# Groups from a quarter's two halves in turn, and three of four window sums returned through SBUF

**Profile.** The page is one execution under the profiler, slowest core; times in us unless marked ns, Lnnn a source line. Parts: engine busy times, 40 slices in busy tenths (PEclk is TensorE's granted clock), DMA queues, the critical chain, the costliest instruction groups (busy, mean ns, idle before and its releaser), DMA issues. The chain is left out here.

```text
span 5301.3 us, 118273 instructions
## 1 busy us (share of the span) xinstructions
PE 4543.1 (86%) x29424; PEld 3660.2 (69%) x29424; DVE 2923.1 (55%) x8277; ACT 1786.1 (34%) x3641; POOL 3233.3 (61%) x3577
## 2 busy tenths in 40 slices
PE   7799999987999999888999999206999999569953
PEld 6677777767777777686777777105888898444433
DVE  3345544533444545434545544576777676765577
ACT  2222222222222222232222222464444444223367
POOL 1488888842888888616888888115888888000034
PEclk9999999999999999999999999657999999889965
DMA  7788888878778778697878888577999999550257
GB/s 264 226 186 186 186 185 187 186 196 281 153 156 156 155 156 155 130 313 176 156 156 155 156 156 156 158 278 183 195 193 193 192 193 183 165 197 0 90 198 277
DMA packets 722928, 962.64 MB, mean 182 GB/s; under 512 B 98375, under 2 KB 602758, under 8 KB 722854
## 3 DMA queue, kind: packets, MB, share of 16 engines
q0 software_dynamic: 315568, 455.80, 44.6%
q1 hardware_dynamic: 403910, 504.85, 31.9%
q10 hardware_dynamic: 3376, 1.12, 0.1%
HBM read 580.16 MB, written 381.22 MB: 181 GB/s over the span
## 5 line engine op out<-in xcount | busy, mean ns | idle before, releaser
L742 POOL DMA_DIRECT2D sums<-window_sums_m x1176 | 1081.7, 1409 | 148.2 <-issue 82.6
L674 POOL DMA_INDIRECT gathered_m<-sums,numbers_m x784 | 785.1, 1001 | 259.4 <-issue 246.1
L1090 ACT COPY window_sums_m<-ps_sum_m 128x512 f32<-128x512 f32 x588 | 315.7, 589 | 1407.4 <-PE ps_sum_m L1031 1397.8
L1017 PE MATMUL ps_turn_m<-target_row_m,windows_m 128*128 128x128 f32 x4704 | 624.4, 276 | 0.0
L973 PE MATMUL ps_msg_m<-Wm2n_sb,hidden_m 128*128 128x128 f32 x4704 | 579.5, 276 | 2.7 <-issue 2.7
L1017 PEld LDWEIGHTS ps_turn_m<-target_row_m,windows_m 128*128 128x128 f32 x4704 | 575.7, 193 | 0.0
L1031 PE MATMUL ps_sum_m<-messages_m,spread_m 128*128 128x128 f32 x4704 | 573.6, 275 | 2.4 <-DVE messages_m L1145 2.4
L1133 DVE TENSOR_SCALAR hidden_m<-ps_hidden_m,bm_col 128x512 f32<-128x512 f32 x294 | 220.9, 751 | 604.1 <-PE ps_hidden_m L963 604.1
L1145 DVE TENSOR_TENSOR messages_m<-ps_msg_m,bm2n_all 128x512 f32<-128x512 f32 x294 | 203.3, 691 | 635.5 <-PE ps_msg_m L973 635.5
L959 PE MATMUL ps_hidden_m<-turned_m,Wm_sb 128*128 128x512 f32 x1176 | 553.3, 593 | 0.0
L963 PE MATMUL ps_hidden_m<-turned_m,Wm_sb 128*128 128x512 f32 x1176 | 552.6, 592 | 0.0
(11 more groups left out here) (181 smaller groups left out, 7242.6 us busy)
## 6 DMA issues: line engine op xcount, KB each, us to landing
sums<-window_sums_m POOLq DMA_DIRECT2D x588, 128.0 KB
sums<-window_sums_m POOLq DMA_DIRECT2D x294, 192.0 KB
sums_in_u<-sums SPq DMA_DIRECT2D x98, 512.0 KB, 4.0
sums<-new_sums_u POOLq DMA_DIRECT2D x98, 512.0 KB, 4.4
windows_m<-sums SPq DMA_DIRECT2D x392, 128.0 KB
near_offsets_m<-near_table SPq DMA_DIRECT2D x294, 128.0 KB
windows_m<-sums SPq DMA_DIRECT2D x196, 192.0 KB
attn_sums<-zeros SPq DMA_DIRECT2D x99, 272.0 KB, 3.0
```

The lines of the kernel that those rows point to most:

```text
L674: pool.indirect_dma_start(out=into, out_offset=None, in_=table, in_offset=bass.IndirectOffsetOnAxis(ap=index, axis=0)).then_inc(s["gathere ...
L742: pool.dma_start(window_of(table, bases[j], j), rows_in, accum_op=ALU.add).then_inc(s["scattered"][b][j], 16)
L1017: mm = pe.matmul(to, windows[b][:, FIRST[j] + c, :], target_row[b][:, FIRST[j] + c, :], start=(c == 0), stop=(c == SPANS[j] - 1))
L1090: last = act.copy(window_sums[b][:, 4 * u:4 * u + 4, :].rearrange("p c f -> p (c f)"), ps_sum[u][:, :])
```

**Starting point.**

| what | before |
|---|---|
| median of 3 runs | 5310.53 us |
| the profiled execution, its span | 5303.13 us, 5301.3 us |
| TensorE busy, share of span | 4543.1 us, 86% |
| GpSimd busy | 3233.3 us, 61% |
| VectorE busy | 2923.1 us, 55% |
| ScalarE busy | 1786.1 us, 34% |
| software DMA queue (gathers, accumulations and GpSimd's stores), share of 16 engines | 44.6% |
| hardware DMA queue of SP, share | 31.9% |

**Computes.**

```python
dst = minimum((50000 * uniform(...) ** 2.0).astype(int32), 49999); dst sorted, src in the same order
for _ in range(3):
    e = relu(concat([h[src], h[dst]]) @ Wm1 + bm1) @ Wm2 + bm2
    m = segment_sum(e, dst, N)
    h = relu(concat([h, m]) @ Wn + bn)
x = layernorm(x + h)
# attention over the same edges: K[src], V[src], Q[dst], edge features;
# msg = V[src] * exp(clip(sum(K[src] * Q[dst] * Eh))); wV, Z = segment sums over dst
# then batch norm, feed-forward, batch norm, residual, layernorm
```

**Change tried.** A quarter is cut in two halves, and b = 0 groups come from its first half, b = 1 groups from its second. Spans differ by half: (1, 1, 2, 3) and (1, 2, 2, 3), so 7 or 8 chunks. Set-up checks the new limits. In the message passes stream 3's targets are gathered (a fifth gather) and transposed, not picked from a window. The sums of streams 0 to 2 are no longer accumulated by DMA: SP loads the rows of the table (a band), VectorE adds the product in PSUM to them, and ScalarE's queue stores them back. Stream 3 is still copied by ScalarE and accumulated by GpSimd. Each of these waits only for the group two earlier, of the same half. The sums of a group are made one step later on TensorE, before the second layer of the next group. In the attention stage all four streams are still picked and accumulated, with the new spans, order and wait.

```diff
-SPANS = (1, 2, 2, 3)
-FIRST = (0, 1, 3, 5)
-ALIKE = ((0,), (1, 2), (3,))
-CHUNKS = sum(SPANS)
-WINDOW = P * max(SPANS)
-PICKED = (0, 1, 2, 3)
-FETCHED = tuple(j for j in range(TILES) if j not in PICKED)
-GATHERS = TILES + len(FETCHED)
+SPANS = ((1, 1, 2, 3), (1, 2, 2, 3))
+FIRST = tuple(tuple(sum(spans[:j]) for j in range(TILES)) for spans in SPANS)
+ALIKE = (((0, 1), (2,), (3,)), ((0,), (1, 2), (3,)))
+CHUNKS = max(sum(spans) for spans in SPANS)
+WIDEST = max(max(spans) for spans in SPANS)
+WINDOW = P * WIDEST
+TABLE_AT = (0, 0, 1, 3)
+TABLE_CHUNKS = 6
+LAG = 3
+PARTS = ((0, 1), (2,), (3,))
+PART_AT = (0, 3, 5)
...
+PASS_PLAN = Plan(picked=(0, 1, 2), returned_parts=(0, 1))
+ATTEND_PLAN = Plan(picked=(0, 1, 2, 3), returned_parts=())
...
-def gather_and_add_windows(g, s, pool, runs, gathers, window, n_pairs):
+def load_base(g, eng, i, b, j):
+
+    return eng.value_load(g.bases[0:1, bass.ds((i + b * g.PAIRS) * TILES + j, 1)], min_val=0, max_val=g.N - WINDOW)
+
+
+def gather_and_add_windows(g, s, pool, runs, gathers, window, n_pairs, plan):
 
 
     def add_group(i, b):
-        bases = [pool.value_load(g.bases[0:1, bass.ds(i * 2 * TILES + b * TILES + j, 1)], min_val=0,
-                                 max_val=g.N - WINDOW) for j in range(TILES)]
+        if not plan.accumulated:
+            return
+        bases = {j: load_base(g, pool, i, b, j) for j in plan.accumulated}
         pool.wait_ge(s["result_ready"][b], i + runs + 1)
 
-        wait_for_scatters(s, pool, 1 - b, i + runs + b)
+        wait_for_scatters(s, pool, b, i + runs, plan.accumulated)
         gate(g, pool)
-        for j in range(TILES):
+        for j in plan.accumulated:
             table, rows_in = window(b, j)
-            pool.dma_start(window_of(table, bases[j], j), rows_in, accum_op=ALU.add
+            pool.dma_start(window_of(table, bases[j], b, j), rows_in, accum_op=ALU.add
                            ).then_inc(s["scattered"][b][j], 16)
...
+def load_bands(g, s, sp, runs, i, b, table, bands, plan):
+
+
+    bases = {j: load_base(g, sp, i, b, j) for j in plan.returned}
+    for j in plan.returned:
+        sp.wait_ge(s["scattered"][b][j], 16 * (i + runs))
+        gate(g, sp)
+        sp.dma_start(bands[b][:, chunks_in_sums(b, j), :].rearrange("p c f -> p (c f)"), window_of(table, bases[j], b, j)
+                     ).then_inc(s["bands_loaded"][b], 16)
+
+
+def return_bands(g, s, act, runs, i, b, bases, window, plan):
+
+
+    for u in plan.returned_parts:
+        act.wait_ge(s["bands_added"][b], (i + runs) * len(plan.returned_parts) + u + 1)
+        gate(g, act)
+        for j in PARTS[u]:
+            table, rows_in = window(b, j)
+            act.dma_start(window_of(table, bases[j], b, j), rows_in).then_inc(s["scattered"][b][j], 16)
+
+
+def load_windows(g, s, sp, runs, i, b, table, windows, plan):
...
+                def step(i, b, with_bands):
+                    if with_bands:
+                        load_bands(g, s, sp, runs, *ahead(i, b, -2), g.sums[k % 2], bands, plan)
+                    load_offsets(g, s, sp, runs, i, b, g.near_table, near_offsets, "target_rows_found")
+                    load_windows(g, s, sp, runs, i, b, table, windows, plan)
+                    zero(i, b)
+
+                step(0, 0, False)
+                step(0, 1, False)
+                for i in loop(sp, 1, PAIRS):
+                    step(i, 0, True)
+                    step(i, 1, True)
+                for b in range(2):
+                    load_bands(g, s, sp, runs, PAIRS - 1, b, g.sums[k % 2], bands, plan)
 
...
             def turn_sources(i, b):
-                pe.wait_ge(s["gathered"][b], (i + runs + 1) * 16 * GATHERS)
-                pe.wait_ge(s["turn_copied"][0], (i + runs) * 2 + b)
+                n = (i + runs) * 2 + b
+                pe.wait_ge(s["gathered"][b], (i + runs + 1) * 16 * plan.gathers)
+                pe.wait_ge(s["turn_copied"][0], n)
                 turn(b, 0, s["ends_turned"][0])
-
-            def pick_targets(i, b, tiles):
-
-                if tiles[0] == 0:
-                    pe.wait_ge(s["turn_copied"][1], (i + runs) * 2 + b)
-                    pe.wait_ge(s["target_rows_found"][b], i + runs + 1)
-                    pe.wait_ge(s["windows_loaded"][b], (i + runs + 1) * 16 * len(PICKED))
-                for j in tiles:
+                if plan.fetched:
+                    pe.wait_ge(s["turn_copied"][1], n)
+                    for j in plan.fetched:
+                        mm = pe.transpose(ps_turn[1][:, j * P:(j + 1) * P], gathered[b][1][:, j, :], g.ident[:, :])
+                    mm.then_inc(s["ends_turned"][1], 1)
+
+            def pick_targets(i, b):
+
+                pe.wait_ge(s["turn_copied"][1], (i + runs) * 2 + b)
+                pe.wait_ge(s["target_rows_found"][b], i + runs + 1)
+                pe.wait_ge(s["windows_loaded"][b], (i + runs + 1) * 16 * len(plan.picked))
+                for j in plan.picked:
                     to = ps_turn[1][:, j * P:(j + 1) * P]
-                    if j in FETCHED:
-                        mm = pe.transpose(to, gathered[b][1][:, j, :], g.ident[:, :])
-                        continue
-                    for c in range(SPANS[j]):
-                        mm = pe.matmul(to, windows[b][:, FIRST[j] + c, :], target_row[b][:, FIRST[j] + c, :],
-                                       start=(c == 0), stop=(c == SPANS[j] - 1))
-                if tiles[-1] == TILES - 1:
-                    mm.then_inc(s["target_rows_picked"][b], 1)
+                    for c in range(SPANS[b][j]):
+                        mm = pe.matmul(to, windows[b][:, FIRST[b][j] + c, :], target_row[b][:, FIRST[b][j] + c, :],
+                                       start=(c == 0), stop=(c == SPANS[b][j] - 1))
+                mm.then_inc(s["target_rows_picked"][b], 1)
 
             def sum_windows(i, b):
                 n = (i + runs) * 2 + b
                 pe.wait_ge(s["messages_ready"], n + 1)
                 pe.wait_ge(s["spread_ready"][b], i + runs + 1)
 
-                pe.wait_ge(s["result_ready"][1 - b], i + runs + b)
-                for j in halves[0] + halves[1]:
-                    u, at = place_of(j)
-                    for c in range(SPANS[j]):
-                        mm = pe.matmul(ps_sum[u][:, (at + c) * D:(at + c + 1) * D], spread[b][:, FIRST[j] + c, :],
-                                       messages[:, j, :], start=True, stop=True)
-                mm.then_inc(s["combined"], 1)
+                pe.wait_ge(s["bands_added"][1 - b], (i + runs + b) * len(plan.returned_parts))
+                if plan.accumulated:
+                    pe.wait_ge(s["result_ready"][1 - b], i + runs + b)
+                for u, streams in enumerate(PARTS):
+                    for j in streams:
+                        at = part_of(b, j)[1]
+                        for c in range(SPANS[b][j]):
+                            mm = pe.matmul(ps_sum[u][:, (at + c) * D:(at + c + 1) * D],
+                                           spread[b][:, FIRST[b][j] + c, :], messages[b][:, j, :],
+                                           start=True, stop=True)
+                    mm.then_inc(s["combined"], 1)
 
             def windowed(pe):
 
-                def step(i, b, last):
-                    then = (i + b, 1 - b)
+                def step(i, b, first, last):
+                    then, earlier = ahead(i, b, 1), ahead(i, b, -1)
                     first_layer(i, b)
                     if not last:
                         turn_sources(*then)
-                        pick_targets(*then, [0, 1])
+                    if not first:
+                        sum_windows(*earlier)
                     second_layer(i, b)
                     if not last:
-                        pick_targets(*then, [2, 3])
-                    sum_windows(i, b)
+                        pick_targets(*then)
 
                 turn_sources(0, 0)
-                pick_targets(0, 0, [0, 1, 2, 3])
-                for i in loop(pe, 0, PAIRS - 1):
-                    step(i, 0, False)
-                    step(i, 1, False)
-                step(PAIRS - 1, 0, False)
-                step(PAIRS - 1, 1, True)
+                pick_targets(0, 0)
+                step(0, 0, True, False)
+                step(0, 1, False, False)
+                for i in loop(pe, 1, PAIRS - 1):
+                    step(i, 0, False, False)
+                    step(i, 1, False, False)
+                step(PAIRS - 1, 0, False, False)
+                step(PAIRS - 1, 1, False, True)
+                sum_windows(PAIRS - 1, 1)
...
             def copy_window_sums(i, b):
 
-                wait_for_scatters(s, act, b, i + runs)
-                act.wait_ge(s["combined"], (i + runs) * 2 + b + 1)
-                for u in range(2):
-                    last = act.copy(window_sums[b][:, 4 * u:4 * u + 4, :].rearrange("p c f -> p (c f)"),
-                                    ps_sum[u][:, :])
-                last.then_inc(s["result_ready"][b], 1)
```

(129 more changed lines are left out.)

237 lines of the change are left out of this document (135 added, 102 removed).

**Predicted.** The prediction took TensorE as the limit of the message passes, at 9.25 us per group falling to 8.5; 5310 - 218 (passes) - 15 (attention) + 10 (set-up, drain) gave about 5087 us, predicted as 5085, between 5040 and 5185 us.

**Outcome.** Faster: a run takes 3.5% less time than it did.

The kernel takes 5124.23 us (median of four runs, 5121.49 to 5132.2) against 5310.98 us before on the same chip: ratio 0.9648, 95% interval 0.9633 to 0.9664, 187 us less. The profiled execution took 5122.5 us.

A forecast was written before the change was run, and what follows sets the result against it.

The forecast's parts named there:

- a gain from TensorE doing fewer chunk products: Message passes: 3.5 x 0.22 us less for picks, 0.5 x 0.22 less for sums, one transpose more; about 0.74 us per group, 218 us.
- five gathers and one accumulation: GpSimd in message passes: gathers take 6.7 us and the accumulation 0.9 to 1.4, together 7.6 to 8.1 us, under TensorE's 8.5.
- The sum: Whole kernel: 5310 us less 218 for the passes, less 15 for attention, plus 10 for set-up and drain, about 5087 us.
- the one that asked whether the added work fits: Message passes: GpSimd's 7.6 to 8.1 us and VectorE's added work, busy 426 of 870 us before, fit beside TensorE's 8.5 us period.
- the band loads: Message passes: bands loaded two groups ahead have a whole period for landing and return.
- the 10 us put down for set-up and drain: Longer set-up checks and one more step of drain per pass add perhaps 10 us.
- the 15 expected: Attention stage: half a chunk in eight fewer loads and accumulations, with DMA busy 0.84, gains 15 us.
- The way to end slower: Message passes: queue chain or GpSimd's gathers stretch the period to 9.4 us, about 5355 us; slower by over 0.2% given 0.08.
- the chain from a band's landing to its load, sum and return: Message passes: this chain, now on three engines' queues, could stretch the period to 9.4 us, about 5355 us.
- GpSimd's five gathers: Message passes: gathers waiting for a result that comes a step later could stretch the period to 9.4 us, about 5355 us.

**Why the prediction was right, and which term was off.**

**The main cause.** The forecast was a gain from TensorE doing fewer chunk products: TensorE without a gap at 9.25 us per group, 3.5 chunk products of 0.22 us less for picks and half a one less for sums, one transpose more. That is what happened in two of the three passes: the second and third fell from 921 us to 845 and 842 us, in the third 8.45 us per group, with TensorE still busy in 700 of 700 us. The proof is the run that gave TensorE 3.5 redundant chunk products per group and changed nothing else: 5284 us in all, passes of 918 to 922 us, as before the change. With TensorE's load put back, the new order, the bands and the relaxed waits, all left in, gave next to nothing (ratio 0.9962). That they are needed to make room for the gather is shown for the bands; the order and the waits were not varied alone.

**The room on GpSimd.** The forecast had five gathers and one accumulation at 7.6 to 8.1 us, just under TensorE's period. They fit: in the third pass GpSimd works about 7.4 us per group, by its busy time and the pauses between gathers (486 and 126 us in 700), and then waits for ScalarE's copy before its accumulation. With the gather and all four accumulations on GpSimd, a group took 10.17 us and the kernel 5545 us. So the part that returns three sums through SBUF is needed, and the gather without it is a loss.

**The term that was mis-sized: the first pass.** The sum took 0.74 us off each of 3 x 98 groups, 73 us per pass. The later passes gave 76 and 79 us, the first only 18 us (922 to 904). The step that failed is the one that asked whether the added work fits: it counted GpSimd and VectorE, and only said of the band loads that they had a whole period for landing. It never added up what SP has to execute. Per group SP now issues three loads of bands (the table rows that the sums are added to), the offsets, three windows and, in the first pass, a store of zeros, and loads six bases (the rows' numbers, for the addresses) into registers. In the first pass its records show no gap of over 0.15 us, at 9.12 us per group; in the third 15.7 us of such gaps in 600, so about 8.2 us of work under TensorE's 8.45. The trace of the kernel before would have told most of it: there SP waited 185 of 600 us in the first pass and 240 in the third, so it worked 6.4 and 5.6 us per group. Three bands at 0.6 us and their bases at 0.65 us, less one window load at 1.16 us (costs measured after the change), give an estimate of 9.0 and 8.2 us. With stream 3 picked from a loaded window again and the bands kept, one transfer and one base load more per group made SP the limit in every pass (9.56 us per group in the third, 5437 us in all). With the offsets (from which VectorE builds `target_row`) issued by ScalarE, every byte kept, the first pass fell from 904 to 870 us and the kernel to 5088 us (0.9571 of before, against 0.9648).

In the total this miss is partly covered by others. The sum had a gain of 223 us, and the two profiled executions differ by 180: the first pass lacks 55 us and the attention stage 8, but the later passes gave about 10 us more than forecast, and the 10 us put down for set-up and drain do not show.

**Why the zeros hurt more than their issue.** Moving only the zeros to ScalarE's queue should have freed SP by 0.56 us per group and gave 6 us in the pass; SP's base loads grew from 0.35 to 0.42 us in the mean instead. With all zeros stored before the pass it took 843 us. So the stores cost SP issue time and longer base loads. In the run with the zeros on ScalarE's queue, the 96 base loads that began within 2 us of the end of a zero's issue (400 to 1000 us of the span) took 0.80 us in the mean, and the 256 that began 3 to 7 us after one 0.27 us. The zeros are not the only cause of long loads: single ones of 1.0 us stand in the second pass of the change, and the run that stored the zeros first had means of 0.35 and 0.34 us in its later passes, which store none. The path on which loads and stores meet stays open.

The Trainium skill, "DMA: Bandwidth & Descriptors", section "Issuing engines are not separate DMA queues", says that issuing from several engines only saves the sequencer's time to initiate a DMA, usually small beside the DMA. Here that saving counts, since SP had no idle time: the offsets' issue of 0.33 us with 0.25 us around it, moved to ScalarE in every group, was worth 35 us in the first pass.

**The small terms.** The attention stage gave 7 us of the 15 expected; no run varied it, so why it gave less is open. The stages outside the passes and the attention, for which 10 us of set-up and drain were put down, add up to about no change.

**The way to end slower.** The forecast named two threats that would stretch the period to 9.4 us: the chain from a band's landing to its load, sum and return, and GpSimd's five gathers. In the later passes neither did: TensorE is busy in 639 of 640 us of the second and 700 of 700 of the third. The first pass came near it with 9.12 us, but by SP's stream, and without a wait of SP for a returned band.

**What to carry to other kernels.**

When TensorE runs without a gap, count its products: here each one removed was worth its start-to-start time, and a run that adds them back as redundant products shows whether that was the cause. But add up every engine's new work, and an issuing engine's too: transfers times issue time, plus the register loads that give their addresses, none of which counts as busy in the profile. An issuing engine whose instructions follow each other with no wait for a semaphore can be the bottleneck like a compute engine. Here it showed as VectorE's wait for a small transfer that stood behind others in SP's queue.

**What the runs showed of the hardware.**

After the change a transfer's issue on SP took 0.33 to 0.36 us (first pass of the change, 400 to 1000 us), about 0.6 us from one band's issue to the next (three in 1.50 us), and 1.16 us where a base load stands between (three window loads in 2.66 us). The median base load is 0.27 us in SP's records after the change, the mean 0.30 us in the third pass and 0.35 us in the first. Single ones took up to 1.13 us there, and up to 1.79 us in the run with the zeros, stores of 272 KB, on ScalarE's queue. The Trainium skill, "DMA: Bandwidth & Descriptors", section "Latency and other measured facts", gives a floor of about 600 ns for a `tensor_load`. SP's records of that name are shorter here, 0.26 us at least, and for the record the measurement decides. With the register work and the range check behind it one base costs SP 0.63 to 0.68 us from load to load where the load is undisturbed, so the Trainium skill's figure fits the whole step.
